# Waits between the first load issues on one queue of an eight-core attention and MLP kernel

### What is the reference?

```python
k = split_heads(x @ Wk.T + bk)                    # x: 8 x 2048 x 1024
logits = einsum('bhld,hdf->bhlf', k, W0) - 0.5 * sum(k * k, axis=-1, keepdims=True)
alpha = softmax(logits over (L, NF))
N = einsum('bhlf,bhld->bhfd', alpha, v)           # v = x @ Wv.T + bv
...                                               # q, phi, output projection, layer norm, MLP, layer norm
```

### What was edited?

Five waits, for earlier loads' semaphores, are put between GpSimd's issues; weight piece 1 is issued ahead of `w0pb` and `negmask_s`. Nothing else differs.

```diff
             for i in range(4):
                 g.dma_start(xt[:, i * 1024:(i + 1) * 1024], xT[:, i * 1024:(i + 1) * 1024]
                             ).then_inc(d_x0[i], 16)
+
+            g.wait_ge(d_x0[0], 16)
+            g.dma_start(w1[:, 1024:2048], wk[:, 1024:2048]).then_inc(d_wk[1], 16)
+            g.wait_ge(d_x0[2], 16)
             g.dma_start(w0pb[:], w0pair).then_inc(d_w0, 16)
             g.dma_start(negmask_s[:], negmask).then_inc(d_w0, 16)
-            for i in range(1, 8):
+            g.wait_ge(d_x0[3], 16)
+            g.dma_start(w1[:, 2048:3072], wk[:, 2048:3072]).then_inc(d_wk[2], 16)
+            g.dma_start(w1[:, 3072:4096], wk[:, 3072:4096]).then_inc(d_wk[3], 16)
+            g.wait_ge(d_wk[1], 16)
+            g.dma_start(w1[:, 4096:5120], wk[:, 4096:5120]).then_inc(d_wk[4], 16)
+            g.wait_ge(d_wk[2], 16)
+            for i in range(5, 8):
                 g.dma_start(w1[:, i * 1024:(i + 1) * 1024], wk[:, i * 1024:(i + 1) * 1024]
                             ).then_inc(d_wk[i], 16)
+            g.wait_ge(d_wk[5], 16)
             for i in range(1, 4):
                 g.dma_start(xt[:, i * 4096:(i + 1) * 4096], xT[:, i * 4096:(i + 1) * 4096]
                             ).then_inc(d_xt[i - 1], 16)
```

### Where does the old version spend its time?

The page is one execution under the profiler, slowest core; times in us unless marked ns, Lnnn a source line. Parts: engine busy times, 40 slices in busy tenths (PEclk is TensorE's granted clock), DMA queues, the critical chain, the costliest instruction groups (busy, mean ns, idle before and its releaser), DMA issues.

```text
span 431.4 us, 6658 instructions; the slowest of 8 cores (429.3 to 431.4 us)
## 1 busy us (share of the span) xinstructions
PE 384.2 (89%) x2121; PEld 181.8 (42%) x2121; DVE 224.3 (52%) x453; ACT 194.6 (45%) x351; POOL 61.5 (14%) x72
## 2 busy tenths in 40 slices
PE   0599999979999989999999999988899859979880
PEld 0155555535444454544444444433444424424330
DVE  0046888760100076332245666776788881057884
ACT  1045555531111133358747677676623300136775
POOL 8400000010000002014422222333300006000000
PEclk9999999989999999999999999999999989968996
DMA  7999999999920000000000000000000006904444
GB/s 92 162 167 172 160 165 181 167 166 166 174 40 1 2 0 8 1 2 0 2 1 2 2 2 2 0 2 1 1 2 2 1 0 87 155 16 189 190 194 194
DMA packets 9426, 30.91 MB, mean 72 GB/s; under 512 B 1425, under 2 KB 2065, under 8 KB 8498
## 3 DMA queue, kind: packets, MB, share of 16 engines
q0 software_dynamic: 6368, 21.90, 32.3%
q1 hardware_dynamic: 3026, 8.61, 5.1%
HBM read 44.01 MB, written 8.39 MB: 121 GB/s over the span
## 4 chain that ended last, share of the span: by engine, by line
PE 70%; DVE 11%; DMA 7%; issue 6%; ACT 3%; POOL 2%; DVEq 0%; ACTq 0%; POOLq 0%
PE pb L348 13%; PE pb L429 13%; PE pb L320 13%; PE pb L453 11%; PE pb L408 4%; DMA w<-convb,expidx 3%; DMA w<-wk 3%; PE pb L496 2%; DVE lnst L917 2%; PE pb L334 2%; DVE lnst L918 2%; PE pb L441 2%; PE pb L484 2%; PE pb L336 2%; PE pb L509 2%
## 5 line engine op out<-in xcount | busy, mean ns | idle before, releaser
L320 PE MATMUL pb<-xt,w 128*128 128x512 bf16 x256 | 64.9, 396 | 15.8 <-DMA xt<-xT 13.8
L408 PE MATMUL pb<-w,xt 128*128 128x512 bf16 x256 | 62.3, 392 | 2.6 <-ACT yt L666 1.8
L453 PE MATMUL pb<-gt,ekr 128*128 128x512 bf16 x256 | 60.5, 379 | 2.0 <-DVE yt L789 2.0
L429 PE MATMUL pb<-xt,w 128*128 128x512 bf16 x256 | 60.5, 380 | 0.0
L348 PE MATMUL pb<-ekr,xr 128*128 128x512 bf16 x256 | 57.6, 387 | 0.9 <-ACT ekr L589 0.9
L967 POOL TENSOR_TENSOR ekr<-ekr,kring 128x512 bf16<-128x512 bf16 x32 | 36.9, 1152 | 108.8 <-ACT kring L628 108.8
L584 ACT ACTIVATE kring<-pb,smallsb 128x512 bf16<-128x512 f32 x32 | 22.0, 688 | 51.2 <-PE pb L320 51.2
L320 PEld LDWEIGHTS pb<-xt,w 128*128 128x128 bf16 x256 | 24.0, 100 | 42.6 <-issue 21.8
L803 DVE TENSOR_REDUCE mx<-pb 128x8 f32<-128x512 f32 x32 | 22.0, 688 | 37.6 <-PE pb L441 37.6
L408 PEld LDWEIGHTS pb<-w,xt 128*128 128x128 bf16 x256 | 25.2, 101 | 36.0 <-issue 9.4
L348 PEld LDWEIGHTS pb<-ekr,xr 128*128 128x128 bf16 x256 | 25.3, 100 | 31.8 <-issue 3.3
(11 more groups left out here) (136 smaller groups left out, 463.1 us busy)
## 6 DMA issues: line engine op xcount, KB each, us to landing
out<-yt SPq DMA_DIRECT2D x16, 512.0 KB, 2.7
xr<-xtok POOLq DMA_DIRECT2D x4, 1024.0 KB, 53.2
xt<-xT POOLq DMA_DIRECT2D x3, 1024.0 KB, 32.4
w<-wk POOLq DMA_DIRECT2D x8, 256.0 KB, 16.9
w<-wv POOLq DMA_DIRECT2D x1, 2048.0 KB, 73.8
w<-wo POOLq DMA_DIRECT2D x1, 2048.0 KB, 86.8
w<-wq POOLq DMA_DIRECT2D x1, 2048.0 KB, 99.0
w<-wbase POOLq DMA_DIRECT2D x1, 2048.0 KB, 31.8
```

The costliest lines, as they stand in the source:

```text
L320: mm = t.matmul(pb[i % 2][:, 0:512], w1[:, c * 1024 + kc * 128:c * 1024 + kc * 128 + 128], xt[:, ltb * 4096 + kc * 512:ltb * 4096 + kc * 5 ...
L408: mm = t.matmul(bank[:, 0:512], x2t(lt, kc), w1[:, wb:wb + 512], start=(kc == 0), stop=(alone and kc == C - 1))
L429: mm = t.matmul(pb[n % 2][:, 0:512], w2[:, wb:wb + 128], xt[:, xb:xb + 512], start=(kc == 0), stop=(kc == C - 1))
L453: mm = t.matmul(pb[5 + half][:, 0:512], phi((lt // 4) * 8 + c)[:, (lt % 4) * 128: (lt % 4) * 128 + 128], gt[:, c * 1024 + half * 512:c * 1 ...
```

### How long did it take before?

| what | value |
|---|---|
| median of three runs | 434.95 us |
| the profiled execution, its time | 433.22 us |
| the profiled execution, its span on the slowest core | 431.4 us |
| TensorE busy in the span | 384.2 us (89%) |
| share of the chain that ended last, TensorE | 70% |
| share of that chain, loads of `w1` from `wk` | 3% |
| idle time of L320's matmuls before they start | 15.8 us, 13.8 of it put down to the loads of `xt` |
| GpSimd issues `xt` blocks 1 to 3 | from 9.04 to 10.76 us |
| GpSimd issues the last load (`w2` from `wq`) | at 15.13 us |

### What was expected?

Once fed, the key stage was taken as bound by TensorE; block 1's 5.4 us lead shrinks to about 3.5 us at block 8, shifting the rest: 434.95 - 3.5 = 431.4 us, range 428.8 to 434.6.

### What happened to the run time?

The edit cost 1.1% of the run time.

The change made the kernel slower: 439.64 us median against 435.09, a ratio of 1.0112 with a 95% interval of 1.0065 to 1.0159. A second comparison on another occasion gave 439.69 against 434.13 us, 1.0134 (1.0116 to 1.0153). The profiled execution took 439.69 us, its slowest core 437.8 us, against 433.22 and 431.4 before. One correction: the change has six waits, not the five that the text ahead of the result counts (three for parts of the first token block, three for weight pieces 1, 2 and 5).

A forecast was written before the change was run, and what follows sets the result against it.

The forecast's parts named there:

- where the change acts and what decides: Key stage: bound by TensorE once fed; block 8's need for the second token block caps the gain at about 3.5 us.
- block 1: Key stage's second block: start at about 14.5 us against 19.87, 5.4 us sooner, first token block through at 12.8.
- The step that failed: Second token block, issued at about 22 us, lands near 34, so block 8 gains about 3.5 us instead of 5.4.
- The rival: Waits at key stage's start lose 2 us at four gaps; block 8 stalls past 37.72; about 440 us; chance 0.07.

### Why was the prediction wrong?

The forecast was 431.4 us, a gain of 3.5 us; the kernel became about 4.6 us slower (439.64 against 435.09), and 5.6 in a second comparison of the same two kernels (439.69 against 434.13).

**The main cause.** Each wait left only one to three loads in flight, so GpSimd's queue ran thin and the loads that the key stage still needed landed late, on some cores of each pair later than on others. From 18 to 30 us a core moved 123 GB/s on average instead of 166. On the slowest core the second token block released block 8, the first that needs it, at 43.51 us instead of 37.72. That stall and the lower clock right after it made the next stage start 8.4 us later, some of which came back, and the span grew by 6.0 us. The strongest evidence is the run with the same six waits, each placed one group of loads later, so that one group more was in flight: it took 433.2 us against 433.44 before, no loss. With the first three waits alone the loss was 0.36%, with the last three alone 0.61%, with all six 1.34%, about 1.6, 2.6 and 5.8 us.

**Right: where the change acts and what decides.** The prediction said that the second token block, needed by block 8, would cap the gain, and that the start of the key stage shifts the rest of the kernel. Both held. With the order changed and no wait at all, block 8 waited for that load on every core, and the time was within the noise of before (432.35 against 433.44 us).

**Right in direction, too large: block 1.** It was to start 5.4 us sooner, at about 14.5 us. It started at 16.63 on the profiled core, some 3 us sooner, and between 15.95 and 18.05 on all cores. The first token block was to be through at 12.8 us. GpSimd's wait for its third part ended only at 13.9 to 16.0 us, depending on the core, and the last pair of block 0's matmuls ran at 14.7 to 16.8, on the mean of the cores 0.7 us sooner than before: moving less behind these loads hardly sped them up. The prediction also put block 0's own time at nothing. Its four pairs of matmuls follow each other at 1.25 us at best, so block 1 could not start before about 5 us after the first pair, which ran at 9.4 to 12.7 us.

**The step that failed.** The second token block was to be issued "after weight piece 5, at about 22 us", and to land near 34: "The same bytes must move before it, but with less interleaving behind". The 22 us price the waits at nothing: that is about when ten pieces of 256 KB are through at the 155 GB/s of the unbroken queue (an estimate: 0.88 MB by 10 us, then 1.74 MB / 0.155 = 11.2 us). The wait for weight piece 2 alone held GpSimd for 6.44 us on the profiled core, and the last for 3.87 us; the rate sank to 92 to 124 GB/s from 14 to 30 us, 0.71 MB short between 18 and 30 us, or 4.2 us. The block was issued at 27.5 to 31.9 us, depending on core and execution. From there to the start of block 8 it took 9.4 to 12.0 us, about the 12 that the prediction had allowed; so block 8 started at 38.0 to 43.5 us. A second stall was not foreseen at all: block 2 waited 2.90 us for weight piece 2, which undid block 1's lead.

**The rival was near the truth.** The prediction named gaps between landing and next issue as the way to the slower side, with block 8 released at 43 us and a time of about 440 us, and gave it a chance of 0.07. The price was right, and the gaps are there: from 24 to 26 us, right after the wait for piece 2, the profiled core moved 42 GB/s where it had moved 170. But a wait did not cost its gap as such; with one group of loads more in flight six waits cost nothing. The chance was far too low, and the prediction gave no row that spoke against the rival.

**What the mean hides.** The slowest core sets the time, so a change can cost by spreading the cores. Taking the mean of the eight spans, and of the executions compared, the whole change is 3.3 us longer than before in the second comparison (433.3 against 430.0 us), of 5.8 us lost; the rest is spread. The quickest and slowest core lie 8.8 us apart on average, against 5.0 before. With the last three waits alone about two thirds of the loss is spread: the mean core is 0.9 us longer (430.4 against 429.5), the distance 9.4 us instead of 4.3.

What stays open is why one core of a pair gets its loads first: it was not tried with the other core of the pair silent.

### What carries over to other kernels?

Short times from issue to landing are no aim in themselves: a queue that is always full makes each load look slow and still delivers the most. Before putting a wait between loads, compare the bytes left in flight at that wait with the time a load takes to land: here one to three pieces of 256 KB were too few, and one group more was enough to lose nothing. Where the slowest of several cores sets the time, look at each core's release times, since a change can leave the mean almost alone and still cost by spreading the cores.

### What did the runs show of the hardware?

- Two neighbouring cores seem to draw on one supply. With the last three waits alone, cores 0 and 1 moved 191 and 146 GB/s from 30 to 38 us where before they moved 173 and 168: the sum changed by 4 GB/s, the shares by 18 and 22. On the other pairs the sum fell by 10 to 26 GB/s, and the quicker core again moved more than before (182 to 191 GB/s). That the supply is shared is not shown by a run with one core of a pair silent.
- With few loads in flight a 256 KB load is slow too. Weight piece 2, issued at 15.77 us with at most two loads of 256 KB and a small one ahead of it, released block 2 at 23.60 us, 7.8 us later.
- The granted clock fell after many stalls in the key stage, not after all. On the profiled core TensorE was idle for 2.90 us before block 2; the granted clock was 0.50, that is 1.2 GHz, from 24 to 26 us, and the block's eight matmuls took 3.56 us, where blocks at the full clock took 1.89. On core 6 of the same execution it was idle for 3.32 us, the clock stayed at 1.00 and block 2 took 1.89 us.
- With such a stall a later fall of the clock often went missing. Before, the slowest core's next stage (L348) ran from 92.9 to 152.1 us with matmuls of up to 634 ns; with the change repeated, core 5's ran from 101.3 to 158.9 us with none above 389 ns, 1.6 us shorter. Seven of the eight cores showed such a fall in this stage before, and one of eight with the change repeated. Why is not shown.
